# Two-layer gated cross-attention kernel: split first query-weight load, GpSimd identity, max subtraction over 128 rows, reordered engine programs

## Chip, cores and metric

One Trainium2 chip, all 8 cores. Each core computes one batch row of the same program on its own copy of the weights; the cores exchange nothing. The time is the device time of the slowest core in microseconds (us).

## What is computed

Per batch row there are 256 tokens of width 256 (x) and 77 context tokens. The reference, cut to what matters:

```python
x = x + tanh(g_xattn[0]) * xattn0(layernorm(x), ctx, ctx)   # 16 heads of 16, softmax over 77 keys, q/k/v/out weights
x = x + tanh(g_ffn[0])   * bit_ffn(layernorm(x))            # ternary weights, 8-bit activations, 256 -> 1024 -> gelu -> 256
x = x + tanh(g_xattn[1]) * xattn1(layernorm(x), ctx, ctx)   # as the first, logits divided by the scale
x = x + tanh(g_ffn[1])   * experts(layernorm(x))            # 8 experts 256 -> 256, top 1, times its probability
```

## The kernel before

The 256 tokens are two tiles of 128 rows. Objects hold the tiles and semaphores of one stage of one tile: A0[0], A0[1] (first attention), FF[0], FF[1] (ternary feed-forward), A1[0], A1[1] (second attention), EX[0], EX[1] (experts). Each of the five engines has one program: helper functions are defined and then called in an order written out by hand, with a semaphore wait inside each helper. There is no planner and no loop; an engine that waits holds back everything behind it in its list. Those lists are lines 664 to 796 (TensorE), 948 to 1044 (ScalarE), 1369 to 1530 (VectorE) and 1620 to 1673 (GpSimd). SyncE issues the loads in order (L358 to L376).

One attention of one tile goes: VectorE statistics (L1054), mean, centring (L1084); TensorE transposes (`query_turn`, L425) and ScalarE copies them out (`turned`); TensorE makes queries (L453) and scores of 16 heads (L470), 4 PSUM banks; VectorE takes the row maxima (`row_max`, L1118); TensorE turns them (`max_turn`, L479), ScalarE copies them out negated in bf16 (`max_turned`, L819), TensorE adds them to the scores (`subtract_max`, L492) by a product of `minus_maxT` with `head_ones`, a matrix that spreads each head over its 77 keys; ScalarE takes the exponential (`soft`, L826), scaled by `rstd` of GpSimd (L1542); TensorE transposes the probabilities (`probs_turn`, L504), ScalarE copies the high half (`probs_turned`) and VectorE makes the low half (`probs_low`, L1125); TensorE multiplies by the value blocks (L509); VectorE divides (`heads_inverse` L1131, `heads` L1136); TensorE transposes and multiplies by the output weights, whose rows are centred by GpSimd from sums of VectorE (`out_weight_sums`, L1292); VectorE adds the result (`attn_out`, L1148). For A0[0] the two halves of heads go separately (`parts` is 2), and so for A1[0].

Most ScalarE copies have one line, L802. The statistics of the ternary weights (`weight_abs`, L852 on ScalarE, L1154 on VectorE), their mean and inverse (VectorE L1160 to L1170), rounding (GpSimd, L1585) and sign (`ternary`, ScalarE L860) run beside the first attention; the feed-forward then needs all four pieces of w1 (`hidden`, L573) and of w2 (`ff_out`, L598). `bias_high`, `bias_low` (L1287), `router_high`, `router_low`, `expert_high` split later weights into two fp16 parts. `gelu_table` (L927) and `exp_table` (L923) make ScalarE load a function table early. `keep_warm` (L661) issues products whose result nobody reads.

The identity matrix (`ident`) and small masks are the first 182 columns of `pack_a`, one load issued by ScalarE. The first query weights `wq0` are one load of 256 KB:

```python
sp.dma_start(wq0_sb[:, :, :].rearrange("p c n -> p (c n)"), wq0).then_inc(s_wq0, 16)   # L360
```

## Time and profile before

| | us |
|---|---|
| time, median of 3 runs | 73.15 (72.64 to 74.31) |
| profiled execution, its own time | 72.59 |
| its span (slowest core, core 4) | 70.8 |
| spans of the other seven cores | 68.7 to 69.8 |

The time of the profiled execution is 1.79 us longer than its span: what lies before the first and after the last recorded instruction. All times in rows are microseconds from the start of a core's span. PE is TensorE (PEld its weight loads), DVE VectorE, ACT ScalarE, POOL GpSimd, SP SyncE. Except where a group says otherwise, rows are of core 4.

### The profile page before, as it was taken

The page shows a single profiled execution, that of the slowest core. Times are in us where ns is not written, and L with a number is a line of the kernel's source. Part 1 is how long each engine was busy: PE and PEld are TensorE (multiplying, and loading weights), DVE is VectorE, ACT ScalarE, POOL GpSimd, SP SyncE. Part 2 cuts the span into 40 slices and gives each one's busy share as a digit, 9 for nine tenths or more (in the row PEclk, how much of TensorE's full clock was granted, in tenths as well). Part 3 has the DMA queues.
Part 4 walks back from the last instruction along what each step waited for, and adds up shares of the span by engine and source line. Part 5 has one row for each costly group of instructions (what it writes and reads, how often), then busy time and mean ns, then how long its engine had stood idle before and what let it go on. Part 6 is the DMA issues. An engine that isn't in the chain of part 4 may idle for free.

```text
span 70.8 us, 1525 instructions; the slowest of 8 cores (68.7 to 70.8 us)
## 1 busy us (share of the span) xinstructions
PE 61.6 (87%) x537; PEld 39.9 (56%) x538; DVE 53.6 (76%) x162; ACT 45.5 (64%) x109; POOL 34.0 (48%) x60
## 2 busy tenths in 40 slices
PE   4993799979798999999959997999998999999940
PEld 2452785468375958423747775575686465455720
DVE  3083608574999989998999978559469999999970
ACT  0712032799999999899998888999983635120000
POOL 1000090000546986499330999995997759500000
PEclk9999559999999999999999999999999999999999
DMA  0958999999689891000000000000000000000022
GB/s 3 306 78 267 317 294 296 352 333 333 81 123 300 333 417 74 0 9 0 0 0 0 0 5 0 9 0 0 0 0 0 9 0 0 0 0 0 5 74 74
DMA packets 2480, 7.24 MB, mean 102 GB/s; under 512 B 542, under 2 KB 1318, under 8 KB 1832
## 3 DMA queue, kind: packets, MB, share of 16 engines
q1 hardware_dynamic: 2324, 7.05, 33.3%
q10 hardware_dynamic: 148, 0.09, 0.4%
q8 instruction: 4, 0.07, 0.3%
q14 instruction: 4, 0.03, 0.1%
HBM read 6.88 MB, written 0.26 MB: 101 GB/s over the span
## 4 chain that ended last, share of the span: by engine, by line
PE 47%; ACT 19%; DVE 14%; DMA 8%; issue 7%; SPq 1%; DVEq 0%
DMA wq_sb<-wq 8%; PE bank L453 6%; DVE e_acc L1359 6%; PE bank L640 6%; PE bank L425 5%; PE bank L540 4%; PE bank L470 4%; ACT w_r L852 3%; PE bank L492 3%; ACT a0t_probs L826 3%; PE bank L598 3%; ACT f_hid L893 3%; PE bank L405 3%; PE bank L590 2%; ACT a0t_probsT L802 2%
## 5 line engine op out<-in xcount | busy, mean ns | idle before, releaser
L1577 POOL TENSOR_TENSOR ew_low<-ew,ew_high 128x512 f16<-128x512 f32 x8 | 9.1, 1156 | 0.2
L1542 POOL TENSOR_TENSOR a0t_rstd<-a0t_var_eps,minus_half 128x1 f32<-128x1 f32 x2 | 1.1, 552 | 16.4 <-DVE ones L1112 8.5
L1125 DVE TENSOR_TENSOR a0t_probsT<-bank,a0t_probsT 128x512 f16<-128x512 f32 (+1 forms) x12 | 6.7, 596 | 0.9 <-ACT a0t_probsT L802 0.9
L1359 DVE SCALAR_TENSOR_TENSOR e_acc<-bank,e_mix_w,e_acc 128x256 f32<-128x256 f32 x14 | 6.5, 479 | 0.3
L1585 POOL TENSOR_SCALAR w_r<-w,w_inv 128x512 f32<-128x512 f32 x8 | 5.4, 691 | 1.4 <-DVE w_inv L1170 1.4
L1571 POOL TENSOR_SCALAR ew<-ew 128x512 f32<-128x512 f32 x8 | 4.9, 618 | 2.2 <-ACT ew_high L802 1.8
L802 ACT ACTIVATE a0t_probsT<-bank 128x512 f16<-128x512 f32 (+1 forms) x12 | 5.7, 522 | 0.3
L504 PE MATMUL bank<-first,a0t_probs 128*128 128x128 f32 x40 | 5.6, 279 | 0.2
L1118 DVE TENSOR_REDUCE a0t_row_max<-bank 128x8 f32<-128x616 f32 (+1 forms) x3 | 2.9, 1010 | 3.5 <-PE bank L470 3.5
L860 ACT ACTIVATE w_t<-w_r,minus_magic 128x512 bf16<-128x512 f32 x8 | 5.4, 714 | 0.0
L504 PEld LDWEIGHTS bank<-first,a0t_probs 128*128 128x128 f32 x40 | 4.3, 141 | 0.9 <-ACT a0t_probs L826 0.7
L661 PE MATMUL bank<-warm 128*64 128x512 bf16 x10 | 4.0, 553 | 0.9 <-DVE warm L1112 0.9
L802 ACT ACTIVATE ew_high<-ew 128x512 f16<-128x512 f32 x8 | 4.8, 621 | 0.0
L453 PE MATMUL bank<-a0t_xT,wq_sb 128*128 128x128 f32 x16 | 3.2, 363 | 1.6 <-DMA wq_sb<-wq 1.6
L509 PEld LDWEIGHTS bank<-v_blocks,a0t_probsT 128*128 128x128 f16 x120 | 3.9, 97 | 1.1 <-ACT a0t_probsT L802 0.4
L509 PE MATMUL bank<-v_blocks,a0t_probsT 128*128 128x51 f16 x120 | 4.4, 185 | 0.0
L1118 DVE TENSOR_REDUCE a1t_row_max<-bank 128x8 f32<-128x616 f32 (+1 forms) x3 | 3.0, 1002 | 1.8 <-PE bank L470 1.8
L640 PE MATMUL bank<-ew_high,e_xT_high 128*128 128x512 f16 x12 | 3.6, 379 | 0.3 <-ACT e_xT_high L802 0.3
L453 PEld LDWEIGHTS bank<-a0t_xT,wq_sb 128*128 128x128 f32 x16 | 2.8, 260 | 1.7 <-DMA wq_sb<-wq 1.7
L852 ACT ACTIVATE w_r<-w 128x512 f32<-128x512 f32 x6 | 3.7, 620 | 0.0
L640 PE MATMUL bank<-ew_low,e_xT_high 128*128 128x512 f16 x12 | 3.6, 379 | 0.0
L1054 DVE BATCH_NORM_STATS2 a0t_stats<-x_in 128x6 f32<-128x256 f32 x2 | 0.9, 428 | 3.5 <-DMA x_in<-x 3.5
(197 smaller groups left out, 164.7 us busy)
## 6 DMA issues: line engine op xcount, KB each, us to landing
w<-w SPq DMA_DIRECT2D x2, 1024.0 KB, 10.6
ew<-experts SPq DMA_DIRECT2D x2, 1024.0 KB, 18.6
layer_sb<-layer SPq DMA_DIRECT2D x1, 1024.0 KB, 14.5
first<-pack_a SPq DMA_DIRECT2D x1, 333.0 KB, 3.2
x_in<-x SPq DMA_DIRECT2D x2, 128.0 KB, 4.2
wq_sb<-wq SPq DMA_DIRECT2D x1, 256.0 KB, 5.8
wv_sb<-wv SPq DMA_DIRECT2D x1, 256.0 KB, 6.3
wo_sb<-wo SPq DMA_DIRECT2D x1, 256.0 KB, 6.4
```

Of the source, the lines that this page charges most:

```text
L453: mm = pe.matmul(q_bank(a, o), wq[a.layer][:, k, o * P:(o + 1) * P], a.xT[:, k, :], start=(k == 0), stop=(k == C - 1))
L504: mm = pe.transpose(a.bank(b)[:, n * P:(n + 1) * P], a.probs[:, c * P:(c + 1) * P], ident)
L509: return pe.matmul(a.bank(3)[:, h * VW:(h + VH) * VW], a.probsT[p][:, c, :], v_blocks[a.layer][v][:, c, :, :].rearrange("p h w -> p (h w)" ...
L640: mm = pe.matmul(e.pair_bank(g)[:, :], xs[:, c, :], ws[:, c, 2 * g:2 * g + 2, :].rearrange("p e o -> p (e o)"), start=(n == 0 and c == 0), ...
L802: return nc.scalar.activation(dst, src, ACT.Copy, **more)
L852: nc.scalar.activation(piece(SUM_CUTS, w12_r, n, i), piece(SUM_CUTS, w12, n, i), ACT.Abs, accum_out=abs_sum[:, n, i:i + 1]).then_inc(s_abs ...
L860: nc.scalar.activation(piece(CUTS, w12_t, n, i), piece(CUTS, w12_r, n, i), ACT.Sign, bias=minus_magic[:, 0:1]).then_inc(s_tern[n], 1)
L1118: V.tensor_reduce(a.row_max[:, i * n:(i + 1) * n].rearrange("p (g h) -> p g h", g=g), all_scores[a.t][:, i * g:(i + 1) * g, :].rearrange(" ...
L1125: V.tensor_tensor(a.probsT[1][:, 4 * b:4 * b + n, :].rearrange("p c s -> p (c s)"), a.bank(b)[:, 0:n * P], a.probsT[0][:, 4 * b:4 * b + n, ...
L1359: V.scalar_tensor_tensor(e.acc[step % 2][:, :], e.expert_psum(n), e.mix_w[:, n:n + 1], before[:, :], ALU.mult, ALU.add).then_inc(e.s_acc, 1)
L1577: G.tensor_tensor(ew_low[:, c, 2 * g:2 * g + 2, :].rearrange("p e n -> p (e n)"), ew[:, c, 2 * g:2 * g + 2, :].rearrange("p e n -> p (e n) ...
L1585: G.tensor_scalar(piece(CUTS, w12_r, n, i), piece(CUTS, w12, n, i), w_inv[:, n:n + 1], MAGIC, ALU.mult, ALU.add).then_inc(s_round[n], 1)
```

## The change

It does the following.
- `wq0` comes in two loads, one for each half of the output columns (128 rows x 2 runs of 512 bytes each), each with its own semaphore; `query(A0[0])` waits for a half ahead of its four products.
- `ident` is made by GpSimd (a memset and an affine_select); the ScalarE load has only the 54 mask columns. `query_turn(A0[0])` and the `pick` copies wait for GpSimd instead of the load.
- `minus_maxT` and `head_ones` have 128 rows, zeros below the used 8 or 16: three more VectorE memsets, one more GpSimd memset of 128x1232, and `subtract_max` multiplies over 128 rows. The second layer uses the first's `minus_maxT`.
- VectorE does `value_ones(0)`, `value_zeros(0)`, `pair_masks(0)` and five memsets ahead of the first statistics.
- The orders of the lists of TensorE, ScalarE, VectorE and GpSimd change; values of semaphores follow. The diff below leaves out TensorE's and VectorE's moves in the expert stage that the text does not speak of.

```diff
-            sp.dma_start(wq0_sb[:, :, :].rearrange("p c n -> p (c n)"), wq0).then_inc(s_wq0, 16)
+            for o in range(C):
+                sp.dma_start(wq0_sb[:, :, o * P:(o + 1) * P],
+                             wq0.rearrange("p (c n) -> p c n", c=C)[:, :, o * P:(o + 1) * P]).then_inc(s_wq0[o], 16)
@@ query
-                if a.layer == 0 and a.t == 0:
-                    pe.wait_ge(s_wq0, 16)
                 pe.wait_ge(a.s_xT, a.nth(1))
                 for o in range(C):
+                    if a.layer == 0 and a.t == 0:
+                        pe.wait_ge(s_wq0[o], 16)
@@ subtract_max
-                    mm = pe.matmul(all_scores[a.t][:, g, :], a.minus_maxT[i][:, :],
-                                   head_ones[0:n, g - 2 * i, :, :, :].rearrange("h o j k -> h (o j k)"),
+                                   head_ones[:, g - 2 * i, :, :, :].rearrange("h o j k -> h (o j k)"),
@@ TensorE's list, first attention and feed-forward
-            keep_warm(9, banks[1][1])
+            keep_warm(8, banks[1][1])
             query_turn(A0[0])
+            keep_warm(1, banks[1][1])
             keys(0, [banks[1][2 + o][:, 0:KEYS] for o in range(C)])
             query(A0[0])
+            gate_rows()
             scores(A0[0])
             query_turn(A0[1])
             values(0, banks[1][3])
-            gate_rows()
             max_turn(A0[0], 0)
             max_turn(A0[0], 1)
             subtract_max(A0[0], 0)
-            subtract_max(A0[0], 1)
             value_rows(0, 0, banks[1][2])
             value_rows(0, 1, banks[1][3])
+            subtract_max(A0[0], 1)
...
             over_turn(FF[0])
+            ff_turn(FF[1])
             hidden(FF[0], 1)
-            ff_turn(FF[1])
...
             ff_out(FF[1], 0)
+            ff_out(FF[1], 1)
             query(A1[0])
-            ff_out(FF[1], 1)
+            query_turn(A1[1])
             scores(A1[0])
-            query_turn(A1[1])
+            keep_warm(1, banks[1][1])
             query(A1[1])
             max_turn(A1[0], 0)
             max_turn(A1[0], 1)
             subtract_max(A1[0], 0)
+            scores(A1[1])
             subtract_max(A1[0], 1)
-            scores(A1[1])
@@ ScalarE
-            nc.scalar.dma_start(first[:, 0:CTX], pack_a[:, 0:CTX]).then_inc(s_consts, 16)
+            nc.scalar.dma_start(first[:, KMASK:CTX], pack_a[:, KMASK:CTX]).then_inc(s_consts, 16)
...
+            value_high(0, banks[1][3])
+            gate_tanh()
             max_turned(A0[0], 0)
-            value_high(0, banks[1][3])
             max_turned(A0[0], 1)
-            gate_tanh()
...
-            ternary(0, 1)
             gelu_table()
             heads_turned(A0[1])
-            router_high()
             ff_square(FF[0])
+            ternary(0, 1)
             ternary(0, 2)
+            ff_turned(FF[0])
             ternary(0, 3)
-            ff_turned(FF[0])
-            bias_high()
...
             ff_turned(FF[1])
+            expert_high(0)
             gelu(FF[0], 0)
             over_row(FF[1])
             gelu(FF[0], 1)
+            router_high()
             square(FF[0])
...
             turned(A1[0])
-            expert_high(1)
-            expert_high(2)
+            exp_table()
             query(A1[0])
             expert_high(3)
+            turned(A1[1])
             expert_high(4)
-            turned(A1[1])
-            exp_table()
+            expert_high(5)
+            bias_high()
             max_turned(A1[0], 0)
+            query(A1[1])
             max_turned(A1[0], 1)
-            query(A1[1])
@@ VectorE
             fixed(b1_rows[:, :], 0.0)
+            value_ones(0)
+            value_zeros(0)
+            pair_masks(0)
+            fixed(A0[0].minus_maxT[0][:, :].bitcast(F32), 0.0)
+            fixed(A0[0].minus_maxT[1][:, :].bitcast(F32), 0.0)
+            fixed(A0[1].minus_maxT[0][:, :].bitcast(F32), 0.0)
             fixed(minus_half[:, :], -0.5)
+            fixed(plus_half[:, :], 0.5)
             stats(A0[0], x_in[0][:, :], s_x[0], 16)
...
-            out_weight_sums(0)
...
             row_max(A0[1])
-            var_eps(A0[1])
+            out_weight_sums(0)
             probs_low(A0[0], 0)
             probs_low(A0[0], 1)
             probs_low(A0[0], 2)
             weight_abs(1, 2)
+            heads_inverse(A0[0])
+            heads(A0[0])
+            pair_masks(1)
+            weight_abs(1, 3)
             weight_sum(0, banks[0][2][:, D:D + SUMS[0]])
-            weight_abs(1, 3)
             weight_mean(0)
             weight_inverse(0)
-            heads_inverse(A0[0])
-            heads(A0[0])
             probs_low(A0[1], 0)
             probs_low(A0[1], 1)
             probs_low(A0[1], 2)
+            out_weight_sums(1)
+            heads_inverse(A0[1])
...
-            router_low()
+            weight_gate()
             ff_round(FF[0])
...
-            weight_gate()
-            out_weight_sums(1)
...
-            bias_low()
...
             hidden_round(FF[0], 0)
+            hidden_round(FF[0], 1)
             hidden_norm(FF[0])
             hidden_max(FF[1], 0)
-            hidden_round(FF[0], 1)
...
             ff_out(FF[1])
-            row_max(A1[0], 0)
+            stats(A1[0], A1[0].x_in[:, :], FF[0].s_x_out, 1)
             mean_var(A1[0], 4)
-            row_max(A1[0], 1)
             var_eps(A1[0])
             centre_rows(A1[0])
             stats(A1[1], A1[1].x_in[:, :], FF[1].s_x_out, 1)
+            row_max(A1[0], 0)
+            row_max(A1[0], 1)
+            router_low()
+            bias_low()
             mean_var(A1[1], 4)
             var_eps(A1[1])
+            centre_rows(A1[1])
@@ GpSimd
+            def identity():
+                G.memset(ident, 0.0).then_inc(s_head_ones, 1)
+                pool.wait_ge(s_head_ones, 1)
+                G.affine_select(ident, ident, pattern=[[-1, P]], compare_op=ALU.not_equal, fill=1.0, base=0,
+                                channel_multiplier=1).then_inc(s_head_ones, 1)
             def masks():
-                pool.wait_ge(s_consts, 16)
+                G.memset(head_ones[:, :, :, :, :], 0.0).then_inc(s_head_ones, 1)
+                pool.wait_ge(s_head_ones, 3)
...
+            identity()
             root(A0[0].rstd, A0[0].var_eps, minus_half, A0[0].s_stats, 4, A0[0].s_rstd)
             masks()
+            out_weight_means(0)
             root(A0[1].rstd, A0[1].var_eps, minus_half, A0[1].s_stats, 4, A0[1].s_rstd)
-            out_weight_means(0)
...
-            x_bias(FF[0])
...
             root(FF[0].hnorm, FF[0].hsum, minus_half, FF[0].s_hsum, 1, FF[0].s_norm)
+            x_bias(FF[0])
             x_bias(FF[1])
```

## Rows read from the trace of the kernel before

**Rows 1.** Spans and granted TensorE clock of two of the eight cores
```profile
core 4: 70.8 us, clock 0.976
core 6: 69.8 us, clock 1.000
```

**Rows 2.** The page: busy time by engine; clock and GB/s in 40 slices
```profile
PE 61.6 (87%) x537; PEld 39.9 (56%) x538; DVE 53.6 (76%) x162; ACT 45.5 (64%) x109; POOL 34.0 (48%) x60
...
PEclk9999559999999999999999999999999999999999
...
GB/s 3 306 78 267 317 294 296 352 333 333 81 123 300 333 417 74 0 9 0 0 0 0 0 5 0 9 0 0 0 0 0 9 0 0 0 0 0 5 74 74
```

**Rows 3.** Windows: length, then busy PE, PEld, DVE, ACT, POOL, clock, DMA
```profile
13.56:24.72 11.16, 10.02 (x142) 7.62 (x143) 9.52 (x27) 11.02 (x27) 4.74 (x10) 1.00 0.91 257
24.72:36.56 11.84, 10.62 (x54) 5.79 (x54) 10.81 (x33) 11.55 (x27) 8.33 (x17) 1.00 0.18 76
```

**Rows 4.** Timeline: start, length, engine, line, [idle before <- what ended it]
```profile
4.56 0.22 DVE L1100 TENSOR_REDUCE pair_mask<-first 128x2 f32<-128x8 f32 x2
4.64 0.44 PE L425 MATMUL bank<-first,a0t_centred 128*128 128x128 f32 x2
...
7.53 2.08 PE L453 MATMUL bank<-a0t_xT,wq_sb 128*128 128x128 f32 x8 [1.60 <-DMA wq_sb<-wq]
...
9.39 1.20 POOL L1609 CAST head_ones<-first 16x1232 bf16<-16x1232 f32 x1
...
9.53 1.34 PE L470 MATMUL bank<-k_blocks,a0t_qT 32*128 32x154 f32 x16
```

**Rows 5.** The same stretch in core 1
```profile
7.51 1.16 PE L453 MATMUL bank<-a0t_xT,wq_sb 128*128 128x128 f32 x8 [1.83 <-DMA wq_sb<-wq]
...
8.53 0.43 DVE L1054 BATCH_NORM_STATS2 a0t_stats<-x_in 128x6 f32<-128x256 f32 x1 [2.49 <-DMA x_in<-x]
8.60 0.98 PE L470 MATMUL bank<-k_blocks,a0t_qT 32*128 32x154 f32 x16
...
9.64 1.50 DVE L1118 TENSOR_REDUCE a0t_row_max<-bank 128x8 f32<-128x616 f32 x2
...
10.85 0.38 PE L556 MATMUL bank<-gate_row,ones 1*128 1x4 f32 x2
...
12.37 1.44 ACT L826 ACTIVATE a0t_probs<-bank,a0t_rstd 128x616 f32<-128x616 f32 x2
```

**Rows 6.** The tile head_ones: duration ns min/median/max of its products
```profile
L492 PE MATMUL bank<-head_ones,a0t_minus_maxT x8: 291/296/300, 13.1 to 20.0; 8*128 8x308 bf16 x4, 16*128 16x308 bf16 x4
```

**Rows 7.** Timeline, first attention
```profile
13.68 0.68 DVE L1292 TENSOR_REDUCE wo_sum<-wo_sb 128x2 f32<-128x512 f32 x1
...
27.72 0.49 DVE L1148 SCALAR_TENSOR_TENSOR a0t_x_out<-bank,gates,a0t_centred 128x257 f32<-128x257 f32 x1
```

**Rows 8.** Timeline, feed-forward
```profile
28.38 0.40 ACT L802 ACTIVATE eb_parts<-eb_sb 8x256 f16<-8x256 f32 x1
...
29.81 1.32 ACT L860 ACTIVATE w_t<-w_r,minus_magic 128x512 bf16<-128x512 f32 x2
...
30.81 0.83 DVE L1287 TENSOR_TENSOR eb_parts<-eb_sb,eb_parts 8x256 f16<-8x256 f32 x1
...
36.56 0.60 ACT L802 ACTIVATE f_hqT<-bank 128x512 bf16<-128x512 f32 x1
...
38.08 0.64 ACT L802 ACTIVATE ew_high<-ew 128x512 f16<-128x512 f32 x1
```

**Rows 9.** Timeline, second attention
```profile
43.46 1.28 ACT L923 ACT_TABLE_LOAD   x1
...
45.00 0.48 ACT L802 ACTIVATE a1t_minus_maxT<-bank 8x128 bf16<-8x128 f32 x2
...
46.76 1.44 DVE L1118 TENSOR_REDUCE a1t_row_max<-bank 128x16 f32<-128x1232 f32 x1 [1.41 <-PE bank L470]
```

**Rows 10.** Windows, expert stage to the last addition
```profile
58.00:68.60 10.60, 10.04 (x66) 5.47 (x64) 10.15 (x31) 1.66 (x6) 3.04 (x4) 1.00 0.01 3
```

More of the change, by code:

```diff
@@ L76, in __init__ @@
         self.row_max = sb(n + "row_max", [P, H])
-        self.minus_maxT = [sb(n + f"minus_maxT{i}", [H // self.parts, P], BF16) for i in range(self.parts)]
+        self.minus_maxT = before.minus_maxT if before else [sb(n + f"minus_maxT{i}", [P, P], BF16) for i in range(self.parts)]
         self.probs = before.probs if before else sb(n + "probs", [P, PC * P])
@@ L322, in flamingo_kernel @@
         s_copy1 = sem("layer1_copies")
-        s_wo_sum = [sem(f"out_weight_sums{n}") for n in range(2)]
+        s_wo_sum = sem("out_weight_sums")
         s_wo_centred = [sem(f"out_weights_centred{n}") for n in range(2)]
@@ L818, in max_turned @@
                 act.wait_ge(a.s_maxT_psum, a.nth(i + 1, a.parts))
-                copy(a.minus_maxT[i][:, :], a.banks[2 * i][0:H // a.parts, SW:SW + P], scale=-1.0).then_inc(a.s_maxT, 1)
+                if a.layer == 0 and i == 0:
+                    act.wait_ge(s_fixed, 5 if a.t else 4)
+                copy(a.minus_maxT[i][0:H // a.parts, :], a.banks[2 * i][0:H // a.parts, SW:SW + P], scale=-1.0).then_inc(a.s_maxT, 1)
             def soft(a, half):
@@ L1024, in _ @@
             probs_turned(A1[0], 1)
+            max_turned(A1[1])
             probs_turned(A1[0], 2)
-            max_turned(A1[1])
-            expert_high(5)
             soft(A1[1], 0)
@@ L1375, in _ @@
             var_eps(A0[0])
-            pair_masks(0)
-            pair_masks(1)
-            value_ones(0)
-            value_zeros(0)
             value_ones(1)
             key_blocks(0, banks[1][2][:, 0:KEYS])
+            fixed(ones[:, :], 1.0)
+            fixed(minus_magic[:, :], -MAGIC)
             key_blocks(1, banks[1][3][:, 0:KEYS])
```

174 lines of the change are left out of this document (85 added, 89 removed).

## Prediction

> **What bounds the kernel now.** I read the cores first. Core 4 ends last, 70.8 us, and is the only one with a lowered clock; the next, core 6, needs 69.8 [rows 1]. The page then shows no single full engine: PE 87%, DVE 76%, ACT 64% of the span, and a clock that falls to half in the fifth slice and recovers after the eighth [rows 2]. So the second view is by stage. From the first exponential to the middle of the feed-forward, 23.0 us, ACT works 22.57 (11.02 + 11.55) and DVE 20.33 [rows 3]: two queues in written order, both nearly full. There a microsecond of work put ahead of something urgent costs almost a microsecond, and a wait removed elsewhere gives nothing. In the last 10.6 us DVE works 10.15 and ACT 1.66 [rows 10]: the additions of the experts set the end.
>
> The head is the third view. PE transposes the first centred rows at 4.64, makes keys, and then idles 1.60 us for `wq0`, which lands at 7.5 [rows 4]. In core 1 it idles 1.83 and `wq0` lands at the same time; its eight query products take 1.16 us and its scores 0.98 [rows 5]. Core 4's take 2.08 and 1.34, at half clock [rows 4]: 0.92 + 0.36 = 1.28 us, which is about what core 4 ends later than the others. `x_in1` lands at 8.5 in core 1 and the first `row_max` starts at 9.64, 1.1 us behind that [rows 5], so it is nearly as late as the scores.
>
> **Part 1, the split of `wq0`.** If the second half lands when the whole landed, half of the products (0.58 us) are done before. The rest is four products, 0.58, then `gate_rows`, now ahead of the scores (two products, 0.38 in the rows [5], about 0.3 of it occupying PE). The sixth of the eight score blocks, for which the first `row_max` waits, then comes about 0.3 us sooner. After that `values` goes straight to `max_turn`, without `gate_rows` in between: another part of those 0.38 us. On ACT `value_high` comes ahead of `max_turned`, which costs up to 0.3 where the turn is ready. Together I take the first exponential 0.45 us earlier, measured from the landing. Bounds: 0, where `x_in1` is as late as in core 1; 0.6, if nothing else binds.
>
> The landing itself can move. The 128 rows of 2 KB become 512 runs of 512 bytes, and one more issue stands in front of `x_in1`. The trace shows no load of 512-byte runs. Nearest is `wq0`'s own flow: the whole 256 KB took about 3 us behind `pack_a`, stalls included. From below, the smaller constants load (27 KB in place of 93) frees 0.2 us at some 300 GB/s, the flow of the slices before 7 us [rows 2]: -0.2. From above, if a run costs half of what a 2 KB row does, the load takes twice its share of about 0.85 us (256 KB at 300 GB/s): +0.9. I take +0.2, near the lower end since bytes, not their count, filled the queue in the rows at hand.
> By the Trainium skill ("DMA: Bandwidth & Descriptors", Specifications) transfers reach line rate from 512 bytes on, which is exactly the new run. By that rule the landing term is 0 and the sum below 0.2 us less; no row here tests it.
>
> **Part 2, identity and zero rows.** The GpSimd memset and select of 128x128 have no row. GpSimd's list began with the root and the cast at 9.39 [rows 4], so it is free from the start; that cast, 1.20 us for 1232 columns, is the nearest price. At 0.2 to 2.4 us for both they end before the transposes need them at 4.64 [rows 4]. Cost 0; without that cover it would be what exceeds 4 us. The added memset of `head_ones` lies between nothing and twice that cast; `masks` is issued behind a root that no longer waits for `ones` (a DVE memset after 8.6 us), so it ends before 9.5 us, ahead of the first `subtract_max` near 12 (the exponential behind it starts at 12.37) [rows 5]. `subtract_max` streams the same 308 columns. Products over 8 rows and over 16 take 291 to 300 ns alike [rows 6]; I take 0 for 128, bounds -0.01 and +0.05 us each, 16 of them, at most 0.4 on the path.
>
> **Part 3, eight DVE instructions ahead of the first statistics.** `value_ones(0)` needs the constants. Two `pair_masks` reductions took 0.22 us at 4.56 [rows 4]; eight instructions of that size or somewhat less take about 0.7. They start when the constants land, near the time of `x_in0`, so the first transposes come 0.5 to 0.8 later, near 5.3, and keys end near 7.0. That is still ahead of the landing at 7.5: cost 0, cover 0.5 us; on a core where `wq0` comes at 6.8 it costs 0.3, but such a core isn't the slowest. With one warm product less in front, PE gets a gap of about 1 us before the transposes and has 0.5 to 0.8 in place of 1.60 before the queries. Seven of eight cores kept their clock before, one of them across 1.83 us [rows 5], so I take it that the long gap's shrinking ends the fall to half clock: the slowest core is then one like core 6, -1.0.
>
> **Part 4, DVE in the first attention.** `out_weight_sums(0)`, 0.68 us at 13.68, used an idle piece [rows 7]. Now it stands between `row_max(A0[1])` and `probs_low`, with ScalarE's copies already there: +0.68. `out_weight_sums(1)`, of the same shape, comes from the feed-forward to ahead of `heads_inverse(A0[1])`: +0.68. `pair_masks(1)` adds 0.1. Against it stands the earlier arrival, -0.45 at the exponential and -0.15 more since the value products no longer sit between query and scores. 0.68 + 0.68 + 0.1 - 0.6 = +0.86; less 0.15 for a wait for the first tile's `w_sum` that the new order avoids: `x_out` of A0[1], at 27.72 before [rows 7], comes +0.7 late.
>
> **Part 5, ACT in the feed-forward.** One `ternary` fewer (0.66, half of a pair of 1.32) runs ahead of the Gelu table load; the wait for `heads_turned(A0[1])` behind the table stays, so its 0.66 lands in the full stretch. `expert_high(0)` (0.64) now stands ahead of the first gelu instead of at 38.08, and `bias_high` (0.40) leaves it [rows 8]. On ACT alone that is 0.66 + 0.64 - 0.40 = 0.9 behind an `x_out` of A0[0] that is 0.55 late; ACT absorbs part of the delay by its own queue, so it doesn't add. I take the copy `f_hqT`, at 36.56 before [rows 8], as +1.1 late. DVE pays some back: both roundings of FF[0] now go together, and 0.83 of `bias_low` [rows 8] leaves. But the copy waits in ACT's queue, not for DVE. After `ff_out` the first new x is +0.95.
>
> **Part 6, second attention.** Before, the Exp table load ran from 43.46 and `max_turned` could start only at 45.00 [rows 9]. Now it is behind `turned(A1[0])`, beside the query products. The cover is PE's: two `ff_out` halves and the queries. But `query_turn(A1[1])` ahead of the scores waits for the second tile, and two statistics of 0.43 [rows 5] with the small steps between them, about 1.1 us, now stand ahead of `row_max`. First exponential about equal; the second tile's scores are some 0.45 earlier, since they no longer follow both subtractions, and `expert_high(5)` leaves the place ahead of the exponentials: -0.2. `router_low`, `bias_low` fill a wait of 1.41 us ahead of `row_max(A1[1])` [rows 9]: 0.
>
> **Part 7, experts.** All 18 additions stay, DVE is full in this stage [rows 10], and a new order among them moves nothing by itself. `centre_rows(A1[1])` leaves (-0.3), while two `expert_high` go ahead of `heads_turned(A1[1])` and of ACT's `router(EX[0])`, which delays the mixing weights by as much. 0, bounds -0.4 and +0.5.
>
> **The sum.** From the profiled 72.59 us: -1.0 (clock) +0.2 (landing) +0.95 (first new x of the feed-forward, with the head's -0.45 in it) -0.2 (second attention) + 0 = 72.54. The median shown is 0.56 above the profiled execution, so I add it: 73.1 us. Against the median of before, 73.15, that is no change; 2% (1.46 us) is about what this kernel's measurement can tell from none.
>
> **Rivals.** A, the sum above: 73.1, chance 0.45.
> B, the moved work finds gaps. My terms of parts 4 and 5 add durations in written order, and the 0.43 us of ACT's and 2.7 us of DVE's idle time in [rows 3] may take it. For: ACT and DVE wait little but not never, and the late copy may not be the last thing PE waits for. Against: ACT is full at 98%. Then +0.95 becomes -0.45 - 0.15 and the rest stays: 72.54 - 1.55 = 71.0, with 0.56 71.55. Chance 0.25; half of it below 71.7.
> C, the clock on the other side. The new gap of 1 us before the first transposes falls into the time in which the clock first rises; on a core where it rises one stage later, keys, queries and scores run at half clock. Price as in core 4: 0.92 + 0.36 = 1.28 us on top of the sum: 73.1 + 1.3 = 74.4. It decides from the point where PE stands still longer before the transposes than it now saves before the queries, which it does if the constants land after `x_in0`. For: core 4 fell with a gap of 1.60. Against: core 1 didn't with 1.83. Chance 0.2.
> D, the split doesn't give its half: runs of 512 bytes land the second half 0.5 us or more later, and `x_in1` behind it. The sum rises by 0.6: 73.7. Chance 0.1.
>
> **The numbers.** Faster by over 2% (below 71.7): most of B's lower half and a little of A: 0.2. Slower by over 2% (above 74.6): nearly half of C, C with D, and some of A, where parts 4 and 5 are mis-sized upward: 0.17. The rest, 0.63, is within. Range 71.5 to 74.8, which takes in B's value and C's.
>
> **What would show it.** Right: PE's query products in two groups of 0.58 us at full clock, with no core at a lowered clock; the 128-row products at 0.29 us; `x_out` of A0[1] 19.6 us after the landing of the second half, against 27.72 - 7.53 - 1.28 = 18.9 before [rows 4, 7]; the copy `f_hqT` 28.85 after it against 36.56 - 7.53 - 1.28 = 27.75 [rows 4, 8]; the Exp table load under the query products. Wrong: the second half landing past 8 us (D); that `x_out` 18.9 us or less after the landing (B); half clock between 5 and 9 us in the slowest core (C); DVE idle over 1 us between `row_max(A0[1])` and that `x_out`, which would void part 4.

## The result, and the profile after

The changed kernel takes 76.35 us (median of four runs, 76.05 to 76.58); the kernel before, beside it, 72.9 us (71.98 to 74.31). The ratio is 1.052, with a 95% interval of 1.047 to 1.057: slower, and outside the predicted range. A ratio compares only executions that lie within 1.5% of the fastest one of their kernel, so from here on each kernel's single cores are given beside it: most of this change's cost is in cores that are late in some executions and not in others.

The view of the cores comes first, as before [rows 1]. Each row is a core's span and the mean clock that its record shows.

```profile
core 0: 70.0 us, clock 1.000
...
core 2: 70.3 us, clock 0.995
...
core 4: 74.6 us, clock 1.000
core 5: 70.0 us, clock 1.000
core 6: 73.0 us, clock 1.000
core 7: 74.2 us, clock 0.996
```

Five cores end at 70.0 to 70.3. Three are 3 to 4.5 us later, and by this column none has a lowered clock. The page of core 4 says the same: PE's row is full, or nearly so, from the fourth slice on, and the clock row, which held the fall `9999559999` before [rows 2], has none.

```profile
PE   4959999997978989989997999989898996999950
...
PEclk9999999999999999999999999999999999999999
```

The durations say something else. First TensorE's timeline in core 4, at the head.

```profile
0.94 3.62 PE L663 MATMUL bank<-warm 128*64 128x512 bf16 x8 [0.94 <-DVE warm L1118]
5.48 0.69 PE L428 MATMUL bank<-first,a0t_centred 128*128 128x128 f32 x2 [0.92 <-DVE a0t_var_eps L1095]
...
6.66 1.99 PE L397 MATMUL bank<-first 128*128 128x77 f32 x8
8.45 2.00 PE L456 MATMUL bank<-a0t_xT,wq_sb 128*128 128x128 f32 x8
...
12.60 1.91 PE L408 MATMUL bank<-wv_sb,first 128*77 128x256 f32 x4
...
15.40 0.69 PE L494 MATMUL bank<-head_ones,a0t_minus_maxT 128*128 128x308 bf16 x2
...
16.66 0.42 PE L494 MATMUL bank<-head_ones,a0t_minus_maxT 128*128 128x308 bf16 x2
```

And the same stretch in core 2, one of the five.

```profile
0.94 3.62 PE L663 MATMUL bank<-warm 128*64 128x512 bf16 x8 [0.94 <-DVE warm L1118]
4.77 0.44 PE L428 MATMUL bank<-first,a0t_centred 128*128 128x128 f32 x2 [0.21 <-DVE a0t_var_eps L1095]
...
5.47 1.12 PE L397 MATMUL bank<-first 128*128 128x77 f32 x8
6.71 0.68 PE L456 MATMUL bank<-a0t_xT,wq_sb 128*128 128x128 f32 x4
7.56 0.71 PE L456 MATMUL bank<-a0t_xT,wq_sb 128*128 128x128 f32 x4 [0.16 <-DMA wq_sb<-wq]
...
9.63 1.03 PE L408 MATMUL bank<-wv_sb,first 128*77 128x256 f32 x4
...
11.34 0.44 PE L494 MATMUL bank<-head_ones,a0t_minus_maxT 128*128 128x308 bf16 x2
```

Keys take 1.99 against 1.12, the value products 1.91 against 1.03, a pair of `subtract_max` 0.69 against 0.44. The query products of core 4 take 2.00, what the slowed core took before, 2.08 [rows 4]. That is the lower of the two levels, 1.2 in place of 2.4 GHz. It lasts from the start until between the two pairs of L494, about 16 us; the record of the granted clock starts only with its first event, so that the time ahead of the first rise stands at 1.000. Core 4's first exponential starts at 16.14, core 2's at 11.81: the 4.3 us by which core 4 ends late are all there before the first exponential.

TensorE's pause before the transposes doesn't sort the cores. In core 3, which ended at 70.3, it was long, and the transposes ran at full clock:

```profile
5.79 0.44 PE L428 MATMUL bank<-first,a0t_centred 128*128 128x128 f32 x2 [1.23 <-DVE a0t_var_eps L1095]
```

In core 6, which ended at 73.0, it was short, and they ran at half clock:

```profile
4.74 0.69 PE L428 MATMUL bank<-first,a0t_centred 128*128 128x128 f32 x2 [0.18 <-DVE a0t_var_eps L1095]
```

Then a second loss, in all eight cores. VectorE's timeline in core 2, where the experts begin:

```profile
54.74 0.23 DVE L1315 SCALAR_TENSOR_TENSOR e_tie<-e_minus_logits,e_minus_max,first 128x8 f32<-128x8 f32 x1
...
55.70 1.13 DVE L1344 SCALAR_TENSOR_TENSOR e_mix_w<-e_tie,e_tmax,e_weight 128x8 f32<-128x8 f32 x1
56.87 0.48 DVE L1365 SCALAR_TENSOR_TENSOR e_acc<-bank,e_mix_w,e_base 128x256 f32<-128x256 f32 x1
57.27 0.48 DVE L1154 SCALAR_TENSOR_TENSOR a1t_x_out<-bank,gates,a1t_centred 128x257 f32<-128x257 f32 x1
```

And GpSimd's beside it:

```profile
54.27 1.32 POOL L1580 TENSOR_SCALAR ew<-ew 128x512 f32<-128x512 f32 x2
55.66 2.27 POOL L1586 TENSOR_TENSOR ew_low<-ew,ew_high 128x512 f16<-128x512 f32 x2
```

An instruction on 128x8 elements takes 1.13 us, and 0.22 for the second tile. It starts 0.04 us behind the first of two GpSimd subtractions, 2.27 / 2 = 1.13 us each, and ends with it. The new x of A1[1] comes 57.27 - 44.02 = 13.25 us after the second layer's first exponential. In core 1 of the kernel before it was 12.17.

The kernel before seems to have the same thing in another place, and the prediction read its row without seeing it: 0.83 us for `bias_low` [rows 8]. In core 1 of before, VectorE:

```profile
29.62 0.83 DVE L1287 TENSOR_TENSOR eb_parts<-eb_sb,eb_parts 8x256 f16<-8x256 f32 x1
```

And GpSimd, adding two tensors of SBUF (`x_bias`), then its small `wo_minus`:

```profile
29.45 0.72 POOL L1564 TENSOR_TENSOR f_x_bias<-a0t_x_out,b_sb 128x256 f32<-128x256 f32 x1
30.15 0.36 POOL L1597 TENSOR_SCALAR wo_minus<-wo_sum 128x2 f32<-128x2 f32 x1
```

In core 2 of after each runs without such a neighbour, and takes about half:

```profile
43.01 0.40 DVE L1293 TENSOR_TENSOR eb_parts<-eb_sb,eb_parts 8x256 f16<-8x256 f32 x1
```

```profile
27.18 0.19 POOL L1606 TENSOR_SCALAR wo_minus<-wo_sum 128x2 f32<-128x2 f32 x1
```

It is so in all eight cores: `bias_low` takes 0.83 to 0.84 us before, 0.40 to 0.41 after. No run tests this place by itself.

The rest of the body hardly moved. These rows of core 2 answer to [rows 7, 8]:

```profile
16.21 0.68 DVE L1298 TENSOR_REDUCE wo_sum<-wo_sb 128x2 f32<-128x512 f32 x1
...
22.18 0.68 DVE L1298 TENSOR_REDUCE wo_sum<-layer_sb 128x2 f32<-128x512 f32 x1
...
25.93 0.49 DVE L1154 SCALAR_TENSOR_TENSOR a0t_x_out<-bank,gates,a0t_centred 128x257 f32<-128x257 f32 x1
```

Both sums now stand ahead of `x_out`, and it still comes 25.93 - 11.81 = 14.12 us after the first exponential, against 27.72 - 13.56 = 14.16 [rows 3, 7].

### The profile page after: what moved, and what is told of

It reads as the page before. It is cut to its first block and busy times, and to the rows that moved or that the text cites. A ratio compares the mean times of both kernels' runs of the same rounds, so it can differ in the third digit from the quotient of the medians.

```text
span 74.6 us, 1537 instructions; the slowest of 8 cores (70.0 to 74.6 us)
## 1 busy us (share of the span) xinstructions
PE 65.7 (88%) x538; PEld 42.6 (57%) x539; DVE 53.7 (72%) x165; ACT 45.5 (61%) x109; POOL 35.6 (48%) x63
## 3 DMA queue, kind: packets, MB, share of 16 engines
q1 hardware_dynamic: 2724, 7.05, 30.7%
## 5 line engine op out<-in xcount | busy, mean ns | idle before, releaser
L506 PE MATMUL bank<-first,a0t_probs 128*128 128x128 f32 x40 | 6.2, 280 | 0.7 <-ACT a0t_probs L832 0.7
L663 PE MATMUL bank<-warm 128*64 128x512 bf16 x11 | 5.1, 590 | 0.9 <-DVE warm L1118 0.9
L511 PE MATMUL bank<-v_blocks,a0t_probsT 128*128 128x51 f16 x120 | 5.0, 186 | 0.4 <-DVE a0t_probsT L1131 0.2
L806 ACT ACTIVATE a0t_xT<-bank 128x256 f32<-128x256 f32 x2 | 0.8, 383 | 4.6 <-PE bank L428 4.6
L832 ACT ACTIVATE a0t_probs<-bank,a0t_rstd 128x616 f32<-128x616 f32 x4 | 3.0, 772 | 0.9 <-PE bank L494 0.6
L494 PE MATMUL bank<-head_ones,a0t_minus_maxT 128*128 128x308 bf16 x16 | 3.4, 316 | 0.1
```

The source lines that it names most:

```text
L506: mm = pe.transpose(a.bank(b)[:, n * P:(n + 1) * P], a.probs[:, c * P:(c + 1) * P], ident)
L511: return pe.matmul(a.bank(3)[:, h * VW:(h + VH) * VW], a.probsT[p][:, c, :], v_blocks[a.layer][v][:, c, :, :].rearrange("p h w -> p (h w)" ...
L663: pe.matmul(bank[0:64, :], warm[:, :], warm[:, :].unsqueeze(1).to_broadcast([P, HALF // 64, 64]), start=True, stop=True)
L806: return nc.scalar.activation(dst, src, ACT.Copy, **more)
```

## Experiments

Undisturbed below is the median span of the cores that are neither late nor slowed in the record; late is a core over 1.4 us above it whose recorded clock is above 0.99. Counts leave out cores with a mean clock of 0.94 or less. A core with a fall is one whose mean clock lies between that and 0.99. The runs e1 to e4 are of one chip, e5 to e8 of a second, e9 to e12 of a third, e13 to e15 of a fourth, and the kernel before ran beside each: its undisturbed cores ended at 69.2, 69.6, 69.2 and 69.4. So a few tenths between runs of different chips show nothing by themselves.

**e1_warm9.** The kernel after, one warm-up product more in front.
```
-            keep_warm(8, banks[1][1])
+            keep_warm(9, banks[1][1])
             query_turn(A0[0])
```


> The changed kernel with nine warm-up products in front instead of eight (the tenth, behind the first transposes, stays). Theory G (the pause of TensorE between its warm-up products and its first transposes decides in which cores the clock rises late): the pause shrinks by 0.43 us, to 0 to 0.8; most cores that rose after 13 us now rise before 7, the slowest core comes down from 74.6 to 70.3 to 71.5 in most executions, time 72.0 to 73.5. Theory H (the new orders behind the head cost the 3.5 us): nothing moves, 76 us.

Median 72.26 us, ratio 1.012 (1.008 to 1.015), undisturbed 70.1. Three of 80 cores are late, up to 74.6, in three of ten runs. One product of 0.4 us gives most of the loss back, not all.

**e2_stats_first.** After, its eight new VectorE instructions moved behind the first tile's statistics.
```
-            value_ones(0)
-            ...
-            fixed(plus_half[:, :], 0.5)
             stats(A0[0], x_in[0][:, :], s_x[0], 16)
             ...
             var_eps(A0[0])
+            value_ones(0)
+            ...
+            fixed(plus_half[:, :], 0.5)
```


> The changed kernel with VectorE's eight instructions (value_ones, value_zeros, pair_masks, five memsets) moved behind the first tile's statistics, as before the change; eight warm-up products stay. Theory G: the first transposes start 0.4 to 0.8 us earlier, about where the eighth product ends, so the pause is nearly gone; time 72.0 to 73.5, as with nine products. Theory W (the missing warm-up product itself, not the pause, makes the clock rise late): unchanged, 75.5 to 76.5. Theory H: 76.

Median 74.1 us over four runs, ratio 1.014 (1.003 to 1.026), undisturbed 69.9, and 9 of 32 cores late. In core 4, 72.9 us, the transposes now start without a pause at 4.55 and still take 0.69, the keys 1.99. So the pause isn't what keeps the clock down; it may add to how long (only two of the nine are over 3 us, six of the eight of after).

**e3_before_warm8.** The kernel before with eight warm-up products in place of nine, nothing else.
```
-            keep_warm(9, banks[1][1])
+            keep_warm(8, banks[1][1])
```


> The kernel before with eight warm-up products instead of nine. Its first transposes start at 4.4 to 5.1 us, the eighth product ends near 4.5. Theory G: a pause of up to 0.6 us; some executions get one core that rises late: median 73 to 75, wide spread. Theory W: as bad as the changed kernel, 76 or more. Theory H: as before, 73.

Median 73.95 us, against 72.56 for before beside it; undisturbed 69.2, 13 of 96 cores late. Over all runs of before 19 of 561 cores are. The ratio, 1.004 (0.998 to 1.010), leaves just the runs with late cores out. Only two of the 13 are over 3 us late.

**e4_before_block_first.** The kernel before with after's block of eight VectorE instructions ahead of the first statistics (three of them as spare memsets, which zero a tile that nothing reads); the other five leave their old places.
```
+            value_ones(0); value_zeros(0); pair_masks(0)
+            V.memset(spare0[:, :], 0.0)
+            ...
             fixed(minus_half[:, :], -0.5)
+            fixed(plus_half[:, :], 0.5)
             stats(A0[0], x_in[0][:, :], s_x[0], 16)
```


> The kernel before with nine warm-up products, but with value_ones, value_zeros, pair_masks, minus_half, plus_half and three memsets of 128x64 (of tiles nobody reads) ahead of the first statistics. The first transposes start at 5.1 to 5.9, the ninth product ends near 5.0. Theory G: a pause of 0.1 to 0.9; late rises in some cores, median 73.5 to 76. Theory W: no product is missing, 73. Theory H: 73.

Median 73.01, ratio 0.992 (0.981 to 1.002), undisturbed 69.3, three of 80 cores late, none by over 3 us. The block alone costs nothing that this shows with nine products in front. 16 of 80 cores have a fall, against 35 of 200 of before beside them. The one that was profiled, core 3, has it at 14 to 18 us and not at the wait for the query weights:

```profile
PEclk9999999965999999999999999999999999999999
```

**e5_warm10.** After with ten.
```
-            keep_warm(8, banks[1][1])
+            keep_warm(10, banks[1][1])
```


> After with ten warm-up products in front in place of eight. Theory (the loss of the kernel after is the missing ninth product; the rest of the change costs about 1 us): the tenth product, some 0.4 us, lies under cover of the query weights' landing, every core runs at full clock, cores 69.5 to 70.5, the same as with nine (72.3 us, ratio about 1.01), and fewer executions above 73.5 than the three of ten with nine. Rival (the eight VectorE instructions ahead of the first statistics are what moves the rise of the clock): a product more in front changes nothing of that, some cores stay at 73 to 75, time 74 to 76.

Median 72.54 us, ratio 0.994 (0.990 to 0.998), and no late core in 94 (two of the 94 have a lowered clock in the record, 0.97, and count as falls). Undisturbed cores 70.4, 0.8 above before's on this chip; e1's with nine were 0.9 above before's on theirs. The tenth product costs nothing that these show.

**e6_before_filled.** Before, with its wait for the query weights partly filled.
```
             keys(0, [banks[1][2 + o][:, 0:KEYS] for o in range(C)])
+            keep_warm(3, banks[1][1])
             query(A0[0])
```


> Before with three further warm-up products between the keys and the first queries, where TensorE stood still for 1.6 to 1.8 us. Theory: no core falls to half clock in the fifth slice (none at 0.976), undisturbed cores stay at 68.6 to 69.7 and the time is 71.3, ratio to before about 0.985. Rival (the fall isn't set by that gap): cores at 0.976 and 70.3 to 71 stay, ratio 1.00; or the three products delay the first queries by what they last beyond the landing, up to 0.3 us.

Ratio 0.989 (0.969 to 1.008), undisturbed 69.8, 0.2 over before's beside it, and 6 of 52 cores still show a fall, against 57 of 180 of before. In one profiled core it came at 15 to 18 us, not at the wait, as in e4 and in the two cores of e11 that fell (14 to 18 us). So falls come at two places, and the wait may have a part in one of them; that isn't shown.

**e7_sums_back.** After with nine products, both `out_weight_sums` back at their old places.
```
             value_low(0, banks[1][3])
+            out_weight_sums(0)
             ...
             row_max(A0[1])
-            out_weight_sums(0)
             ...
-            out_weight_sums(1)
             heads_inverse(A0[1])
             ...
             ff_round(FF[1])
+            out_weight_sums(1)
```
(GpSimd's `out_weight_means(1)` and `centre_out_weights(1, 0)` move behind the second tile's roots.)

> After with nine warm-up products, and the two sums over the output weights back at before's places in VectorE's list (one ahead of the zeroing of the probabilities' rest, the other in the feed-forward behind the rounding of the second tile; GpSimd's means of the second follow). If part 4 is right, two instructions of 0.68 us leave the stretch between the second tile's row maximum and its new x: that x comes 0.7 to 1.2 us earlier counted from the landing, and the cores are 0.5 to 0.9 below those of e1 (70.0 becomes 69.3). If the moved sums find gaps, cores stay at 69.7 to 70.2.

Undisturbed 70.1, as e1. In five of the six undisturbed cores that were profiled the new x of A0[1] comes 13.8 to 14.0 us after the first exponential (14.3 in the sixth), against 14.1. So the moved sums cost at most 0.35 us of the 1.36 that they last. The span agrees: 70.1 against 70.4 in e5, the kernel on the same chip that has them at their new places (and ten products in front).

**e8_whole_load.** After with nine products and one load of `wq0`.
```
-            for o in range(C):
-                sp.dma_start(wq0_sb[:, :, o * P:(o + 1) * P], ...).then_inc(s_wq0[o], 16)
+            sp.dma_start(wq0_sb[:, :, :].rearrange("p c n -> p (c n)"), wq0).then_inc(s_wq0[0], 16)
```


> After with nine warm-up products, the first query weights in one load again. If the split gives what part 1 says (half of the query products, 0.58 us, done before the last bytes, less a landing 0.2 us later), the undisturbed cores come out 0.3 to 0.5 us later than those of e1 (70.0 becomes 70.4). If the split only makes the second half and everything behind it late, they come out equal or earlier, 69.6 to 70.0, and x_in1 lands earlier.

Undisturbed 70.2. That is 0.1 above e1's, but on this chip the split kernels are no faster: e5 (ten products) ended at 70.4, e7 (sums back, which is worth up to 0.35) at 70.1. In the profiled executions the first exponential starts at 11.9 (median of the undisturbed cores), and at 11.95 in e5 as in e7. The split isn't shown to be worth anything. The second half lands somewhat later than the whole: four cores of e8 wait for the whole, until 7.41 to 7.69, and four of e5 for the second half, until 7.50 to 8.11. Core 2 of e5:

```profile
7.16 0.66 PE L456 MATMUL bank<-a0t_xT,wq_sb 128*128 128x128 f32 x4
8.11 0.71 PE L456 MATMUL bank<-a0t_xT,wq_sb 128*128 128x128 f32 x4 [0.29 <-DMA wq_sb<-wq]
```

And core 7 of e8, the latest of its eight:

```profile
7.69 1.13 PE L454 MATMUL bank<-a0t_xT,wq_sb 128*128 128x128 f32 x8 [0.84 <-DMA wq_sb<-wq]
```

Ten of 96 cores are late, so the late cores don't need the split.

**e9_mix_free.** After with nine products, and GpSimd's subtraction held back until the mixing weights are made.
```
             expert_scale(7)
+            pool.wait_ge(EX[0].s_weight, 3)
             expert_low(6)
```


> After with nine warm-up products, and one wait more in GpSimd's list: its subtraction for the seventh pair of expert weights (1.13 us) starts only when VectorE has made the mixing weights of the first tile (the instruction that takes 1.13 us in place of 0.22 and ends with GpSimd's subtraction). Theory (VectorE's instruction with two inputs from SBUF is held for as long as GpSimd works on its own): it takes 0.22 again, the x_out of A1[1] comes 12.3 us after the first exponential of the second layer in place of 13.26, and the undisturbed cores end at 69.2 to 69.4 in place of 70.1; time 71.3. Rival (the long instruction only shows a wait for something else, such as ScalarE's exponential sum, so that the added wait moves nothing): cores 70.0 to 70.3, time 72.2; or the later subtraction delays the last experts, cores up to 71.

Undisturbed cores 69.3, down by 0.8 (before's are 69.2 on this chip as on e1's). VectorE's timeline in core 2:

```profile
55.79 0.23 DVE L1344 SCALAR_TENSOR_TENSOR e_mix_w<-e_tie,e_tmax,e_weight 128x8 f32<-128x8 f32 x1
...
56.46 0.48 DVE L1154 SCALAR_TENSOR_TENSOR a1t_x_out<-bank,gates,a1t_centred 128x257 f32<-128x257 f32 x1
```

GpSimd's:

```profile
56.10 2.27 POOL L1586 TENSOR_TENSOR ew_low<-ew,ew_high 128x512 f16<-128x512 f32 x2 [0.42 <-DVE e_mix_w L1344]
```

0.23 us in place of 1.13, and `x_out` 56.46 - 44.10 = 12.36 us after the exponential. The ratio is 0.983 (0.980 to 0.987), the median 72.86: three of six runs had a late core.

**e10_mix_free_warm10.** Both remedies.
```
-            keep_warm(8, banks[1][1])
+            keep_warm(10, banks[1][1])
             ...
+            pool.wait_ge(EX[0].s_weight, 3)
             expert_low(6)
```


> The same with ten warm-up products in front. The tenth cost 0.35 us on undisturbed cores and took the late rise of the clock away in all cores but for one run disturbed as a die. Both together: cores 69.5 to 69.8, no core above 71 in an undisturbed run, time 71.6 with hardly a run above 72, ratio to before 0.98. If the late rises of nine products come from chance and not from the number, some cores at 73 to 75 are seen here too.

Median 71.51 us, all six runs between 71.23 and 71.89, 48 cores and none late, undisturbed 69.4. Ratio to before 0.985 (0.981 to 0.988): this version is 1.5% faster than before. Beside e9's 69.3 on the same chip the tenth product costs 0.1 at most.

**e11_before_collide.** The mirror in the kernel before.
```
             expert_scale(6)
             gate_rstd(EX[0])
+            pool.wait_ge(EX[0].s_weight, 2)
+            expert_low(6)
             expert_scale(7)
-            expert_low(6)
```


> The mirror: before, with GpSimd's subtraction for the seventh pair of expert weights started just ahead of VectorE's mixing weights (behind the wait for the second step of the weights, and ahead of the scaling of the eighth). Theory (held by GpSimd's instruction): the mixing weights take about 1 us in place of 0.22, the x_out of A1[1] comes 13.1 us after the first exponential of the second layer in place of 12.2, and undisturbed cores end at 70.0 to 70.2 in place of 69.2. Rival (not held): 0.22 us stays, 12.2 and 69.2 stay.

VectorE's timeline in core 2:

```profile
55.05 0.34 DVE L1084 TENSOR_SCALAR a1t_centred<-f_x_out,a1t_mean_var 128x256 f32<-128x256 f32 x1
55.31 1.12 DVE L1338 SCALAR_TENSOR_TENSOR e_mix_w<-e_tie,e_tmax,e_weight 128x8 f32<-128x8 f32 x1
```

And GpSimd's:

```profile
55.21 1.19 POOL L1577 TENSOR_TENSOR ew_low<-ew,ew_high 128x512 f16<-128x512 f32 x1 [0.41 <-DVE e_weight L1332]
```

1.12 us, ending at 56.43 with GpSimd's 56.40. `x_out` comes 12.97 us after the exponential, 0.8 later than before, as expected; from there to the last addition it takes 10.47 in place of 10.63. Undisturbed 69.7, half a microsecond over before, where 0.8 to 1.0 was expected: 0.16 of the delay is caught up behind that x. Ratio 1.009 (1.005 to 1.013).

**e12_high7_back.** After with nine products, ScalarE's `expert_high(7)` back behind its router.
```
             expert_high(6)
-            expert_high(7)
             expert_base(EX[0])
             heads_turned(A1[1])
             router(EX[0])
+            expert_high(7)
```


> After with nine warm-up products, and ScalarE's rounding of the eighth pair of expert weights back behind the first router's exponential, where it stood before; nothing is added. GpSimd's subtraction of the seventh pair follows the scaling of the eighth, so it should start about 0.8 us later than VectorE's mixing weights. If this edit of part 7 is what set off the collision: mixing weights 0.22 us, undisturbed cores 69.2 to 69.5. If the hold comes from another edit, or moves to the next subtraction: cores 70.0 or more.

The mixing weights take 0.23 us again and `x_out` comes 12.35 us after the exponential, so this edit of the change set the collision off. But undisturbed cores end at 69.8, not 69.2 to 69.5: from that x to the last addition it now takes 11.07 us against 10.56 in e9. That is most likely the price of the eighth pair's later rounding; no run tests it.

Three more were to settle the clock. The kernel after has nine products too, as before: eight in front and one behind the transposes.

**e13_mix_free_warm8.** After with the wait of e9 alone.
```
             expert_scale(7)
+            pool.wait_ge(EX[0].s_weight, 3)
             expert_low(6)
```


> After as it is (eight warm-up products in front, one behind the transposes), with only the collision of GpSimd's subtraction and VectorE's mixing weights taken out. Theory (the two losses are separate: 0.85 us on every core from the collision, and about one core in four whose clock rises 3 to 4.5 us late): undisturbed cores 69.3, two or so of the eight cores of a run at 71 to 74, in nearly every run; time 73 to 75.5, ratio above 1.01. Rival (the late cores had something to do with the collision too): all cores 69.3, time 71.3.

Median 73.91 us, undisturbed 69.2, 9 of 44 cores late. There are as many late cores without the collision.

**e14_nine_none** and **e15_eight_two**, both with the wait of e9.
```
-            keep_warm(8, banks[1][1])
+            keep_warm(9, banks[1][1])      (e14; e15 keeps 8)
             query_turn(A0[0])
-            keep_warm(1, banks[1][1])      (e14)
+            keep_warm(2, banks[1][1])      (e15, in place of 1)
             keys(0, ...)
```


> After without the collision, nine warm-up products in front and none behind the transposes: nine in all, as in the kernel after, and only the ninth's place differs (that of before). If the place counts: about one core in twelve late, as in the kernels with nine in front and one behind, median near 71.8. If the number in all counts: one core in four late as in after, median 74. The undisturbed cores stay at 69.3 either way, since the queries wait for their weights.

> After without the collision, eight warm-up products in front and two behind the transposes: ten in all, as in the kernel with nine in front (where one core in twelve was late). If the number in all counts: the same one in twelve. If the place counts: one in four stays late, time 73 to 75.5. The second product behind the transposes delays the keys by 0.2 to 0.4 us, hidden by the wait for the query weights; undisturbed cores 69.3 to 69.5.

e14: median 71.91 us, one of 48 cores late (70.9), none over 3 us. e15: 75.68 us, 10 of 48 late, eight of them by over 3 us, up to 74.1. Nine in all do better when they all stand in front than ten of which two stand behind. One of e15's late cores, in TensorE's timeline:

```profile
0.94 3.62 PE L663 MATMUL bank<-warm 128*64 128x512 bf16 x8 [0.94 <-DVE warm L1118]
5.46 0.69 PE L428 MATMUL bank<-first,a0t_centred 128*128 128x128 f32 x2 [0.90 <-DVE a0t_var_eps L1095]
6.08 1.06 PE L663 MATMUL bank<-warm 128*64 128x512 bf16 x2
7.07 1.99 PE L397 MATMUL bank<-first 128*128 128x77 f32 x8
...
15.81 0.70 PE L494 MATMUL bank<-head_ones,a0t_minus_maxT 128*128 128x308 bf16 x2
```

All kernels built on after, by the warm-up products ahead of the first transposes:

| products in front | kernels | late cores | over 3 us |
|---|---|---|---|
| 8 | after, e2, e13, e15 | 36 of 156 | 19 |
| 9 | e1, e7, e8, e9, e12, e14 | 26 of 368 | 16 |
| 10 | e5, e10 | 0 of 142 | 0 |

The counts differ in the same way on each chip: 9 of 32 with eight (e2) against 3 of 80 with nine (e1); 19 of 92 with eight (e13, e15) against 1 of 48 (e14); 14 of 144 with nine (e7, e8) against none of 94 with ten (e5); 8 of 96 (e9, e12) against none of 48 (e10).

With 36 of 156, some 23% of cores, a run of eight has a late one 1 - 0.77^8 = 88% of the time, if the cores are independent, and the slowest core is the time. But that all four runs of after came out at 76 us is in part bad luck: each had a core over 4 us late. Of the 15 runs of e2, e13 and e15 of which no core is left out, 8 had one over 3 us late; at that rate four in four has a chance of about 8%. e13, whose head is that of after, has a median of 73.91; with the 0.8 to 1.0 us of the collision on top that is 74.7 to 74.9, an estimate of what more runs of after would give.

## Why the prediction was wrong

The forecast was 73.1 us, the range ended at 74.8, and the time is 76.35. What happened is rival C in kind; chance 0.2, price 1.3 us. Its sign, half clock between 5 and 9 us in the slowest core, came true, and the half clock lasted to 16.

**Part 3, and C's price.** That the long gap's shrinking ends the fall to half clock, -1.0, is half right. No core of after shows the fall, and 127 of 561 of before do, at a median of 70.8 us, 1.5 above the undisturbed. Which edit ended it isn't shown: e4, with the block, and e6, with the wait filled, both still have falls, at 14 to 18 us in the cores that were profiled. What the step missed is the first rise. It gave the product taken out of the front a price only as a gap of 1 us, and I took C to be decided by that pause. (The first transposes, forecast near 5.3, start at 4.69 to 5.79, and the pause is 0.1 to 1.2 us.) e2 has no pause and late cores all the same; e15 has the missing product back behind the transposes, and one more, and is no better; e5 has ten in front and none late. The place of the ninth decides how many cores are late. C's price was read from a core that fell for one stage, 0.92 + 0.36 us. A core that hasn't risen yet runs transposes, keys, queries, scores, values and the first maxima at half clock: 4.3 us in core 4.

**Part 7, and what part 5 moved.** The step "0, bounds -0.4 and +0.5" counted queue places. ScalarE's router wasn't delayed by the two roundings ahead of it (in core 2 of after they end at 54.06, and its exponential starts at 54.84, behind VectorE's reduction of 54.55). But with the eighth pair rounded earlier, GpSimd's subtraction starts earlier, and meets the mixing weights. That is +0.9 us on the path to the last x, shown by taking it away (e9, -0.8), by making it in the kernel before (e11, +0.5 at the end, 0.22 to 1.12 in the instruction), and by its trigger (e12). No term or rival of the prediction had it: GpSimd was treated as a queue that frees late or early, not as one that can hold VectorE, although the 0.83 us of `bias_low` in [rows 8] look like such a hold.

**Part 4** was wrong by its whole size. It forecast `x_out` of A0[1] +0.7 from the landing, 1.15 us longer from the first exponential; that stretch is 14.12 against 14.16. Putting the sums back wins 0.35 us of it at most (e7). Where the rest went isn't shown. VectorE is busy 12.04 of the 14.12 us where it was busy 12.08 of 14.16, so as much work left this stretch as came into it. The first of the two sums, at 13.68 [rows 7], had stood in it already. Rival B's price for this part was the right one; its mechanism, that the work goes into idle time, isn't what these figures show, as the idle time is the same, 2.08 us. Core 2's x comes 25.93 - 7.56 = 18.4 us after the second half, below the 18.9 named as the sign against it.

**Part 5** held in its first term: the copy `f_hqT` starts 35.16 - 25.93 = 9.23 us behind that x in core 2, against 36.56 - 27.72 = 8.84 [rows 7, 8]: +0.39, where 1.1 - 0.7 = +0.4 was forecast. From there the first new x takes 1.88 us against 2.18 in core 1 before: -0.3, where 0.95 - 1.1 = -0.15 was forecast.

**Part 6** held: from the feed-forward's first new x to the second layer's first exponential 6.98 us, against 7.05 in core 1 before, and the table load runs from 38.82, under the queries. -0.1, where -0.2 was forecast.

**Part 1** held from the landing on: exponential 11.81 - 7.56 = 4.25 after it, against 12.37 - 7.51 = 4.86 [rows 5], -0.6 where -0.45 was forecast. The second half lands at 7.56 and 7.63 in the two cores of after that wait for it; in the seven cores of before that wait for the whole, the products start at 6.63 to 7.77, a median of 7.26. But the landing took it back. Over the undisturbed cores the first exponential starts at 11.80 (median) in after and at 11.86 before, and e8 shows no gain of the split at all, where the part's 0.45 - 0.2 = 0.25 was forecast. That is rival D in kind, a second half that lands later. It is worth some tenths, and D's sign, a landing past 8 us, shows in e5 alone; it doesn't explain the miss.

**Part 2** held. The products over 128 rows are as long as those over 8 and 16 [rows 6]; the tile `head_ones` in core 2:

```profile
L494 PE MATMUL bank<-head_ones,a0t_minus_maxT x16: 291/296/305, 11.3 to 47.9; 128*128 128x308 bf16 x16
```

**The sum in place of the forecast's.** Before, the undisturbed cores end at 69.3 and the slowest is some 1.5 us behind them: 70.8. After, they end at 70.2, nearly all of the difference being the collision (0.8 in e9, 1.0 in e13), and the slowest is 4.4 behind: 74.6. With the 1.8 us that lie around a span, 76.4.

Without late cores the time would have been near 72.3, which is e1's median, inside the range and 0.8 below the forecast. That would not have made the sum right. It had +0.2 for the landing and +0.95 for the feed-forward's first new x, which comes at 37.04 in the median undisturbed core of either kernel: +0.0. And it had nothing for the collision's +0.9. The two errors nearly cancel.

Open stays which cores are late within one kernel (of the pauses ahead of the transposes, core 3's was 1.23 us and core 6's 0.18, and core 6 was the late one), and what ended before's falls.

## What to carry over

A product that only keeps TensorE busy is a term of the sum, and so is its place: count those ahead of the first real work, and give "hasn't risen" and "fell for a stage" separate prices, the first as all work up to the rise. Where a change lets one engine start sooner, list what then runs beside each short, urgent instruction of the others. And where eight cores must all be in time, a fault in one core of four is a fault in nearly every run: judge such an edit by single cores, as the median alone hides how rare the cause is. And compare the durations of like instructions in the rows at hand: one that lasts twice as long as its like may be held by another engine, as `bias_low` seems to have been.

## What the runs showed of the hardware

- A VectorE instruction with two inputs from SBUF waits inside its own duration while GpSimd subtracts two SBUF tensors: 0.22 to 0.23 us alone, 1.12 to 1.15 beside it, in all eight cores, ending with GpSimd's. `bias_low` took 0.83 us beside GpSimd's `x_bias`, and 0.40 apart from it. It works the other way too: GpSimd's `wo_minus`, 0.19 us alone, took 0.36 beside `bias_low`. The Trainium skill ("SBUF — State Buffer", SBUF: two separate sides) calls the pair of ports that the two engines share an exclusive lock, held for the whole instruction against a VectorE instruction with two SBUF inputs and a GpSimd one that reads SBUF. The hold agrees, with 1.13 us. Its reach doesn't in one place: `e_tie` has two SBUF inputs as well and took 0.23 at 54.74, inside GpSimd's two scalings from 54.27 to 55.59, which read one SBUF tensor each. The measurement decides here: VectorE was seen held by GpSimd's instructions with two inputs from SBUF, not by its scalings.
- VectorE's additions and `x_out`, with one input from PSUM, kept their 0.48 us beside the same subtractions.
- The column of the granted clock reads 1.000 in cores whose products show half clock for the first 16 us. Ahead of the first rise only durations tell.
- Half clock can last long under full work: in core 4 of after TensorE's rows show no pause from the transposes at 5.48 on, and the rise came at about 16. In core 2 it had come by 4.77, with the same eight products in front.
